# GpSimd multiplies gate and up of the dense layer, from copies that ScalarE makes, under a new table of places

## Chip, cores and metric

One core of one Trainium2 chip. The metric is device microseconds (us) of one execution; the median of three runs of the kernel before is 2081.64 us (2081.26 to 2082.69).

## What is computed

32 sequences of 256 tokens by 128 features, float32, go through four residual blocks, each ended by a layer norm. Cut to what matters:

```python
x = _layernorm(x + _L0_attn_ref(x, ...))   # Mamba-like mixer: conv, selective scan over 16 states, W_out
x = _layernorm(x + _L0_ffn_ref(x, ...))    # 8 gated experts of width 128, all of them computed, weighted per token
x = _layernorm(x + _L1_attn_ref(x, ...))   # linear attention with a decay
x = _layernorm(x + _L1_ffn_ref(x, ...))    # product-key experts, and the dense layer of the change:

def _L1_ffn_ref(hidden_states, Wq, keys, down_embed, up_embed, Wg, Wu, Wd):
    ...   # top 8 keys of each half, top 8 pairs, 8 embeddings for each of 4 heads and each token
    mlp = jax.nn.silu(hidden_states @ Wg.T) * (hidden_states @ Wu.T) @ Wd.T
    return mlp + experts_states
```

## The kernel before

The kernel works on one sequence at a time in four stages: **mixer** (first block), **middle** (the eight experts and the attention), **search** (the key search of the last block) and **picks** (its embeddings, its dense layer, its norm). The stages overlap: while picks works on sequence b, search, middle and mixer already work on later ones. Time is cut into **rounds**, one sequence each, and a round into 48 **slots**. A table (`SCAN`, `TURN`, `MLP_IN`, `COEF`, ...) says at which place of its stage each step stands, and `LEAD` by how many slots a stage runs ahead. `weave` walks the slots and writes each engine's instructions in that order; within a slot the four stages take turns in the order of `PE_ORDER`, `ACT_ORDER` or `DVE_ORDER`, and where a step is written with `yield` they alternate instruction by instruction. GpSimd follows `DVE_ORDER`. Nothing in the table is a time: each engine runs its own list strictly in order and stops only at semaphores. A slot number therefore only fixes what stands before what on one engine.

The steps that the text speaks of, with the names in the traces:

- Mixer: TensorE (PE) writes the convolution (`CONV`, c_ps<-x_t,w_conv), then two projections (`PROJ`, `DT`). ScalarE (ACT) makes the softplus, VectorE (DVE) `delta` and `du`. For each of eight pairs of states ScalarE scales (`FEED`, dBu_t), TensorE transposes (`TURN`, b_ps or c_ps<-ident,dBu_t), VectorE scans (`SCAN`, state<-dA,b_ps or c_ps), and GpSimd (POOL) multiplies by C and adds (`STATE_C`, state_c then y_pair). After the eighth GpSimd adds the halves (y_sum), and TensorE starts `MIX_OUT` (b_ps<-w_out,y_sum).
- Middle: for each expert TensorE multiplies (`EXPERT_IN`, mid<-moe_gu,x_t), ScalarE takes silu (e_silu), VectorE multiplies (e_w), TensorE transposes. The attention's scores are multiplied by decays on VectorE (probs) before TensorE reads them (`ATTEND`, mid<-v,probs).
- Search: `KEYS_TOP` (MAX8 on VectorE, top), `KEYS_NAME` (top_i), `NAME_EXPERTS` (a dozen small operations that end at slot_n), `TO_SLOTS`.
- Picks: `HOT` (hot_hi and hot_lo, float16) and `PICKED` (two multiplications into pick, float16) on VectorE, `SPREAD` on TensorE (pick<-pick,hot_lo), `COEF` on VectorE (dots<-pick,dots), `SUM_EXPERTS` on TensorE (pick_sum<-w_up,dots), whose last one signals `peer_done`. The norm that follows (`PICKS_VAR`) is stats_picks on VectorE and four small operations on GpSimd from minus_mean_picks to shift_picks.
- The dense layer lies in picks: for each of four blocks `MLP_IN` on TensorE makes gate in the left and up in the right half of a bank `pick_ps[j % 2]`, ScalarE takes silu of the left half (m_silu), and `MLP_MUL` on VectorE multiplies it by the right half in PSUM (m_h). The bank is free when m_h is done; blocks 2 and 3 and the first two `SPREAD` steps wait for that.

On GpSimd's list a round is: the attention's norm, pairs 0 and 1, the norm of picks, pairs 2 to 7, y_sum, the norm of the mixer, the norm of the experts.

Of the kernel before, what the change touches and what calls it, by code (L numbers as in the profile page):

```python
# [44 lines left out]
PE_ORDER = ("middle", "search", "picks", "mixer")
ACT_ORDER = ("middle", "mixer", "search", "picks")
DVE_ORDER = ("middle", "mixer", "search", "picks")

CONV = 2
PROJ = 5  # L50
DT = 6
DELTA = 10
DECAYS = 11
SCAN = (19, 20, 22, 27, 28, 34, 35, 38)
TURN = (19, 19, 21, 21, 28, 30, 34, 37)
STATE_C = (22, 22, 28, 28, 32, 34, 45, 45)
# [5 lines left out]
LOGITS = 2
DISTANCES = 5
FALLOFF = 6
WEIGHTS = 5
EXPERT_IN = (7, 9, 12, 16, 20, 24, 24, 26)
EXPERT_ACT = (9, 10, 13, 17, 21, 24, 25, 26)
EXPERT_MUL = (7, 8, 14, 17, 20, 21, 25, 27)
EXPERT_TURN = (10, 14, 17, 20, 22, 25, 26, 28)
EXPERT_OUT = (14, 15, 24, 24, 27, 27, 29, 29)  # L70
MOE_VAR = 34
MOE_NORM = 33
X2_TURN = 34
QKV = 35
SCORES = 45
# [15 lines left out]
PICKED = (9, 25)
SPREAD = (16, 16, 20, 20, 30, 31, 35, 35)
COEF = (22, 22, 22, 25, 30, 32, 33, 37)
SUM_START = (25, 37)
SUM_EXPERTS = (25, 25, 30, 31, 39, 42, 43, 44)
PICKS_VAR = 42
# [1379 lines left out]
```

## Time and profile before

| | us |
|---|---|
| median of 3 runs | 2081.64 (2081.26 to 2082.69) |
| the profiled execution's own time | 2082.86 |
| its span, first to last instruction | 2081.0 |
| TensorE busy in the span | 1881.7 |
| VectorE busy | 1773.2 |
| ScalarE busy | 1298.3 |
| GpSimd busy | 876.7 |
| mean granted TensorE clock | 0.964 |

The profiled execution took 1.2 us more than the median. An engine is busy when an instruction of its own runs; a TensorE instruction's recorded end is modelled and overlaps the next one's start, so for the pace of TensorE and VectorE the distances between starts are read, not durations.

### The profile page before, as it was taken

How to read it: one execution, taken by the hardware profiler on the slowest of the kernel's cores; microseconds unless marked ns; L12 is line 12 of the kernel's file. 1: busy time of each engine (PE TensorE's matmuls, PEld its weight loads, DVE VectorE, ACT ScalarE, POOL GpSimd, SP SyncE). 2: the span in 40 equal slices, each digit the busy share in tenths (PEclk: the TensorE clock that was granted, in tenths of full speed). 3: DMA queues.
4: the chain of work that ended last, by engine and by line, in shares of the span. 5: the costliest groups of instructions: out<-in, count | busy, mean ns of one | idle time of the engine just before them, and what ended most of it. 6: DMA issues, size and time to landing. Idle time of an engine off the chain costs nothing.

```text
span 2081.0 us, 43192 instructions
## 1 busy us (share of the span) xinstructions
PE 1881.7 (90%) x14768; PEld 1611.5 (77%) x14768; DVE 1773.2 (85%) x5975; ACT 1298.3 (62%) x3562; POOL 876.7 (42%) x1036
## 2 busy tenths in 40 slices
PE   4477999999999999999999999999999999998876
PEld 2356788888888888888888888888888888887765
DVE  4246999999999999999999999999999999998774
ACT  4465666776666667766666677666666776663421
POOL 2344355543344555533445555434445554334001
PEclk7687999999999999999999999999999999999898
DMA  6111100111111101111111011111110111110000
GB/s 201 44 44 44 44 32 22 44 47 47 45 47 47 45 8 45 47 47 47 45 47 46 8 44 47 47 47 44 47 47 7 45 46 47 47 42 4 3 4 6
DMA packets 33366, 86.87 MB, mean 42 GB/s; under 512 B 4150, under 2 KB 27772, under 8 KB 28796
## 3 DMA queue, kind: packets, MB, share of 16 engines
q1 hardware_dynamic: 32352, 83.91, 11.0%
q8 instruction: 117, 1.92, 0.4%
q14 instruction: 101, 0.83, 0.1%
q10 hardware_dynamic: 796, 0.22, 0.0%
HBM read 79.40 MB, written 4.72 MB: 40 GB/s over the span
## 4 chain that ended last, share of the span: by engine, by line
PE 70%; DVE 21%; ACT 3%; issue 2%; POOL 1%; DVEq 0%; ACTq 0%; POOLq 0%
PE pick L797 24%; PE mid L797 12%; PE pick_sum L797 9%; PE mid_acc L797 8%; PE c_ps L797 5%; DVE hot_lo L1315 3%; PE b_ps L802 3%; PE b_ps L797 3%; DVE state L1065 3%; PE mid L802 3%; PE c_ps L802 2%; DVE dots L1345 2%; DVE hot_hi L1315 2%; DVE pick L1333 2%; DVE pick L1330 2%
## 5 line engine op out<-in xcount | busy, mean ns | idle before, releaser
L564 POOL TENSOR_TENSOR state_c<-state,c_all 128x512 f32<-128x512 f32 x224 | 371.0, 1656 | 24.8 <-DVE state L1065 24.7
L640 ACT ACTIVATE dBu_t<-du_t,b_tok 128x128 f32<-128x128 f32 x1024 | 315.3, 394 | 1.9 <-DVE hi_names L1423 1.4
L592 POOL TENSOR_TENSOR minus_mean_middle<-zero,mean_var_middle 128x2 f32<-128x2 f32 x64 | 12.5, 195 | 707.0 <-DVE mean_var_middle L1047 707.0
L570 POOL TENSOR_TENSOR y_pair<-y_pair,state_c 128x512 f32<-128x512 f32 x224 | 288.6, 1288 | 17.6
L797 PE MATMUL pick_sum<-w_up,dots 128*128 128x128 f32 x2048 | 271.2, 282 | 6.5 <-DVE dots L1345 6.5
L797 PE MATMUL mid<-moe_gu,x_t 128*128 128x256 f32 x1024 | 264.6, 387 | 0.7 <-ACT e_h L622 0.6
L797 PEld LDWEIGHTS pick_sum<-w_up,dots 128*128 128x128 f32 x2048 | 250.1, 195 | 8.7 <-DVE dots L1345 7.1
L797 PE MATMUL pick<-x_t,w_down 128*128 128x256 f32 x1024 | 246.6, 385 | 7.7 <-ACT dots L759 7.0
L759 ACT ACTIVATE dots<-pick 128x512 f32<-128x512 f32 x256 | 149.7, 599 | 111.8 <-PE pick L797 111.6
L797 PEld LDWEIGHTS pick<-x_t,w_down 128*128 128x128 f32 x1024 | 187.7, 191 | 39.3 <-ACT dots L759 15.5
L1145 DVE SCALAR_TENSOR_TENSOR e_w<-e_silu,w_tok,mid 128x128 f32<-128x128 f32 x512 | 153.7, 342 | 60.7 <-ACT e_silu L711 59.6
L797 PEld LDWEIGHTS mid<-moe_gu,x_t 128*128 128x128 f32 x1024 | 182.4, 193 | 23.5 <-ACT e_h L622 1.6
L1345 DVE TENSOR_TENSOR dots<-pick,dots 128x512 f32<-128x512 f32 x256 | 170.8, 679 | 32.7 <-PE pick L797 32.4
L1065 DVE TENSOR_TENSOR_SCAN state<-dA,b_ps 128x512 f32<-128x512 f32 x128 | 154.9, 1210 | 20.2 <-PE b_ps L802 17.1
L711 ACT ACTIVATE e_silu<-mid 128x256 f32<-128x256 f32 x256 | 97.4, 381 | 115.0 <-PE mid L797 114.6
L684 ACT ACTIVATE dA<-delta 128x255 f32<-128x255 f32 x512 | 163.3, 416 | 1.1 <-DVE delta L1054 1.1
L797 PE MATMUL pick<-pick,hot_lo 128*128 128x64 f16 x4096 | 150.0, 195 | 9.8 <-DVE dots L1345 9.3
L797 PEld LDWEIGHTS pick<-pick,hot_lo 128*128 128x128 f16 x4096 | 144.9, 99 | 17.3 <-DVE dots L1345 10.1
L1065 DVE TENSOR_TENSOR_SCAN state<-dA,c_ps 128x512 f32<-128x512 f32 x128 | 154.7, 1209 | 0.0
L1315 DVE TENSOR_TENSOR hot_lo<-lo_names,lo 128x4096 f16<-128x4096 f16 x64 | 148.4, 2318 | 0.0
L797 PE MATMUL mid_acc<-moe_d,e_h 128*128 128x128 f32 x1024 | 141.5, 276 | 0.0
L797 PEld LDWEIGHTS mid_acc<-moe_d,e_h 128*128 128x128 f32 x1024 | 133.1, 193 | 3.4
(213 smaller groups left out, 4121.6 us busy)
## 6 DMA issues: line engine op xcount, KB each, us to landing
c_all<-c_dram SPq DMA_DIRECT2D x32, 2048.0 KB, 7.2
x_in<-in_x SPq DMA_DIRECT2D x32, 128.0 KB, 2.2
out<-x SPq DMA_DIRECT2D x32, 128.0 KB, 1.8
w_down<-in_down_t SPq DMA_DIRECT2D x1, 1024.0 KB, 7.9
hot_lo<-in_expert_lo SPq DMA_DIRECT2D x1, 1024.0 KB, 7.2
moe_gu<-in_moe_Wg SPq DMA_DIRECT2D x1, 512.0 KB, 4.7
moe_gu<-in_moe_Wu SPq DMA_DIRECT2D x1, 512.0 KB, 6.0
moe_d<-in_moe_Wd SPq DMA_DIRECT2D x1, 512.0 KB, 6.9
```

The costliest lines, as they stand in the source:

```text
L564: pool.tensor_tensor(product, state[:, c % RING], c_all[:, 2 * c:2 * c + 2].rearrange("p n t -> p (n t)"), ALU.mult)\
L570: pool.tensor_tensor(y_pair[:], y_pair[:], product, ALU.add).then_inc(pair_added.sem, 1)
L640: last = act.activation(dBu_t[:, c % 2, n, h], du_t[:, h], ACT.Copy, scale=b_tok[:, h, 2 * c + n:2 * c + n + 1])
L684: act.activation(dA[:, n, 1:T], delta[:, 1:T], ACT.Exp, scale=-float(n + 1))\
L711: act.activation(e_silu[:, e % 2], mid_tiles[e % 2][:, :, 0], ACT.Silu).then_inc(e_silu_ready.sem, 1)
L759: act.activation(dots[:, 2 * c:2 * c + 2], pick_ps[c % 2][:].rearrange("p (a t) -> p a t", a=2), ACT.Silu).then_inc(dots_ready.sem, 1)
L797: return pe.matmul(dst, lhs, rhs, start=start, stop=stop)
L802: last = pe.transpose(dst[:, h * P:(h + 1) * P], x[:, h], ident[:])
L1065: vec.tensor_tensor_scan(state[:, c % RING], dA[:, 2 * c:2 * c + 2].rearrange("p n t -> p (n t)"), scan_ps[c % 2][:], 0.0, ALU.mult, ALU.a ...
L1145: last = vec.scalar_tensor_tensor(e_w[:, e % 2, h], e_silu[:, e % 2, h], w_tok[:, h, e:e + 1], mid_tiles[e % 2][:, h, 1], ALU.mult, ALU.mult)
L1315: vec.tensor_tensor(hot[:].rearrange("p g (n e) -> p g n e", e=2), names[:].rearrange("p (n e) -> p n e", e=2).unsqueeze(1).broadcast_to(m ...
L1345: vec.tensor_tensor(part, cells, part, ALU.mult).then_inc(coef_ready.sem, 1)
```

## The change

VectorE no longer makes the dense layer's product. ScalarE copies the up half out of PSUM behind its silu (m_up), and signals after that; the bank is free then, and TensorE waits for that signal. GpSimd multiplies m_silu and m_up, both in SBUF. m_silu and m_up have two buffers each, so ScalarE's block j waits for GpSimd's product of block j-2. The whole table, `LEAD["search"]` and the three orders are replaced too; two lines of the table stand for all.

```diff
-MLP_IN = (6, 9, 9, 14)
-MLP_MUL = (7, 12, 14, 19)
+MLP_IN = (10, 10, 11, 11)
+MLP_MUL = (12, 12, 16, 20)
...
+        m_up = sb("m_up", [2, T])
...  GpSimd, picks():
+                for j in due(MLP_MUL, slot):
+                    pool.wait_ge(m_silu_ready.sem, m_silu_ready.at(b, j + 1))
+                    if j == 0:
+
+                        pool.wait_ge(peer_done.sem, peer_done.at(b, 0))
+                    pool.tensor_tensor(m_h[:, j], m_silu[:, j % 2], m_up[:, j % 2], ALU.mult).then_inc(m_h_ready.sem, 1)
...  ScalarE, picks():
                 for j in due(MLP_IN, slot):
                     act.wait_ge(mlp_done.sem, mlp_done.at(b, j + 1))
-                    act.activation(m_silu[:, j % 2], pick_ps[j % 2][:, 0:T], ACT.Silu).then_inc(m_silu_ready.sem, 1)
+
+                    act.wait_ge(m_h_ready.sem, m_h_ready.at(b, max(j - 1, 0)))
+                    act.activation(m_silu[:, j % 2], pick_ps[j % 2][:, 0:T], ACT.Silu)
+                    copy(m_up[:, j % 2], pick_ps[j % 2][:, T:2 * T]).then_inc(m_silu_ready.sem, 1)
...  TensorE, spread():
                 if n < 2:
-                    pe.wait_ge(m_h_ready.sem, m_h_ready.at(b, n + 3))
+                    pe.wait_ge(m_silu_ready.sem, m_silu_ready.at(b, n + 3))
...  TensorE, picks(), MLP_IN:
-                        pe.wait_ge(m_h_ready.sem, m_h_ready.at(b, j - 1))
+                        pe.wait_ge(m_silu_ready.sem, m_silu_ready.at(b, j - 1))
...  VectorE, picks():
-                for j in due(MLP_MUL, slot):
-                    vec.wait_ge(m_silu_ready.sem, m_silu_ready.at(b, j + 1))
-                    vec.tensor_tensor(m_h[:, j], m_silu[:, j % 2], pick_ps[j % 2][:, T:2 * T], ALU.mult)\
-                        .then_inc(m_h_ready.sem, 1)
-                    yield
```

VectorE's list of a full round, from the norm of picks (stats_picks) to the first `PICKED` (pick), before:

```order
L1042 BN_STATS stats_picks<-pick_sum 128x6 x2
...
L1182 MAX top<-sim 128x8 x16
L1145 SCALAR_TENSOR_TENSOR e_w<-e_silu,w_tok,mid 128x128 x2
L1065 SCALAR_TENSOR_TENSOR state<-dA,c_ps 128x512
L1193 MAX_INDEX top_i<-top,sim 128x8 x8
L1065 SCALAR_TENSOR_TENSOR state<-dA,b_ps 128x512
L1315 TENSOR_TENSOR hot_hi<-hi_names,hi 128x2048
L1315 TENSOR_TENSOR hot_lo<-lo_names,lo 128x4096
L1145 SCALAR_TENSOR_TENSOR e_w<-e_silu,w_tok,mid 128x128 x2
L1065 SCALAR_TENSOR_TENSOR state<-dA,c_ps 128x512
L1372 TENSOR_TENSOR m_h<-m_silu,pick 128x256
...
L1330 TENSOR_TENSOR pick<-hot_hi,p 128x32x64
```

and now:

```order
L1192 MAX top<-sim 128x8 x8
L1325 TENSOR_TENSOR hot_hi<-hi_names,hi 128x2048
L1155 SCALAR_TENSOR_TENSOR e_w<-e_silu,w_tok,mid 128x128 x2
L1075 SCALAR_TENSOR_TENSOR state<-dA,c_ps 128x512
L1325 TENSOR_TENSOR hot_lo<-lo_names,lo 128x4096
L1075 SCALAR_TENSOR_TENSOR state<-dA,b_ps 128x512
L1155 SCALAR_TENSOR_TENSOR e_w<-e_silu,w_tok,mid 128x128 x4
L1075 SCALAR_TENSOR_TENSOR state<-dA,c_ps 128x512
L1203 MAX_INDEX top_i<-top,sim 128x8 x8
L1192 MAX top<-sim 128x8 x8
L1155 SCALAR_TENSOR_TENSOR e_w<-e_silu,w_tok,mid 128x128 x2
L1203 MAX_INDEX top_i<-top,sim 128x8 x8
```

The same instructions stand between the two ends, less one m_h. hot_hi and hot_lo, which followed each other, are parted by an e_w and a scan, and stand earlier.

TensorE's list from the second transpose of the scan's input (`TURN` 1) to the last `SUM_EXPERTS` (which signals `peer_done`), before:

```order
L802 MATMUL c_ps<-ident,dBu_t 128x128 x4
L802 MATMUL mid_acc<-ident,x 128x128 x2
L797 MATMUL pick_sum<-ident,x_t 128x128
L797 MATMUL pick_sum<-mlp_d,m_h 128x128 x4
L802 MATMUL b_ps<-ident,dBu_t 128x128 x4
L802 MATMUL c_ps<-ident,dBu_t 128x128 x4
L797 MATMUL mid_acc<-w_route,x_t 128x8 x2
L797 MATMUL pick_sum<-w_up,dots 128x128 x8
L797 MATMUL mid<-moe_gu,x_t 128x256 x2
```

and now:

```order
L812 MATMUL mid_acc<-ident,x 128x128 x2
L807 MATMUL pick_sum<-ident,x_t 128x128
L807 MATMUL pick_sum<-mlp_d,m_h 128x128 x4
L812 MATMUL c_ps<-ident,dBu_t 128x128 x4
L812 MATMUL b_ps<-ident,dBu_t 128x128 x4
L807 MATMUL mid_acc<-w_route,x_t 128x8 x2
L807 MATMUL pick_sum<-w_up,dots 128x128 x4
L807 MATMUL mid<-moe_gu,x_t 128x256 x2
L807 MATMUL pick_sum<-w_up,dots 128x128 x12
L812 MATMUL c_ps<-ident,dBu_t 128x128 x4
```

`TURN` 1 now stands behind the residual and dense part of pick_sum, next to `TURN` 2; `TURN` 3 stands behind the last `SUM_EXPERTS`.

GpSimd's list now, from the last pair of states to the norm of the experts:

```order
L565 TENSOR_TENSOR state_c<-state,c_all 128x512
L571 TENSOR_TENSOR y_pair<-y_pair,state_c 128x512
L576 TENSOR_TENSOR y_sum<-y_pair 128x256
L618 TENSOR_TENSOR m_h<-m_silu,m_up 128x256 x2
L581 TENSOR_TENSOR minus_mean_mixer<-zero,mean_var_mixer 128x2
...
L586 TENSOR_TENSOR shift_mixer<-minus_mean_mixer,rstd_mixer 128x2
L618 TENSOR_TENSOR m_h<-m_silu,m_up 128x256 x2
L593 TENSOR_TENSOR minus_mean_middle<-zero,mean_var_middle 128x2
```

The four products are inserted around the norm of the mixer; nothing else on this list changed its order.

## Rows read from the trace of the kernel before

**Rows 1.** Windows: six full rounds; length, busy us of each engine, granted clock.
```profile
1003.28:1359.08 355.80, 341.07 (x2766) 294.86 (x2765) 328.48 (x1116) 240.74 (x666) 164.66 (x192) 1.00 0.11 42
```

**Rows 2.** The line of y_sum in 1000 to 1400: ns min/median/max, first and last start.
```profile
L575 POOL TENSOR_TENSOR y_sum<-y_pair x7: 723/724/725, 1002.6 to 1358.7; 128x256 f32<-128x256 f32 x7
```

**Rows 3.** Waits in 1000 to 1400: us in total, times, longest.
```profile
PE mid L797 <- DVE probs L1154: 4.6, 7, 0.7
PE c_ps L802 <- ACT dBu_t L640: 3.5, 7, 0.5
...
DVE m_h L1372 <- ACT m_silu L763: 3.3, 7, 0.5
...
PE c_ps L802 <- DVE state L1065: 3.2, 7, 0.5
...
PE c_ps L797 <- ACT x_dbl L622: 3.0, 7, 0.4
...
PE b_ps L802 <- DVE du L1057: 1.8, 7, 0.3
```

**Rows 4.** Groups by form: count, busy us, mean ns, idle us before.
```profile
L1372 DVE TENSOR_TENSOR m_h<-m_silu,pick 128x256 f32<-128x256 f32 x128 | 52.2, 409 | 33.1 <-ACT m_silu L763 33.1
...
L763 ACT ACTIVATE m_silu<-pick 128x256 f32<-128x256 f32 x128 | 49.1, 384 | 55.5 <-PE pick L797 55.5
...
L575 POOL TENSOR_TENSOR y_sum<-y_pair 128x256 f32<-128x256 f32 x32 | 23.2, 724 | 2.5
```

**Rows 5.** Timeline of PE, one full round: start, us, and idle before.
```profile
1004.31 0.39 PE L797 MATMUL b_ps<-w_out,y_sum 128*128 128x128 f32 x2
...
1014.92 1.09 PE L797 MATMUL pick<-pick,hot_lo 128*128 128x64 f16 x32
...
1027.96 0.94 PE L797 MATMUL mid<-v,probs 128*128 128x129 f32 x6 [0.65 <-DVE probs L1154]
...
1038.73 1.06 PE L797 MATMUL pick_sum<-w_up,dots 128*128 128x128 f32 x8
...
1063.61 0.39 PE L797 MATMUL b_ps<-w_out,y_sum 128*128 128x128 f32 x2
```

**Rows 6.** Timeline of DVE in the same round.
```profile
1027.35 0.56 DVE L1154 TENSOR_TENSOR probs<-mid_acc,decay 128x384 f32<-128x384 f32 x1 [0.23 <-PE mid_acc L797]
...
1029.40 0.69 DVE L1345 TENSOR_TENSOR dots<-pick,dots 128x512 f32<-128x512 f32 x1 [0.23 <-PE pick L797]
...
1040.58 0.49 DVE L1042 BATCH_NORM_STATS2 stats_picks<-pick_sum 128x6 f32<-128x128 f32 x2
...
1042.00 0.61 DVE L1145 SCALAR_TENSOR_TENSOR e_w<-e_silu,w_tok,mid 128x128 f32<-128x128 f32 x2 [0.53 <-ACT e_silu L711]
...
1054.43 2.29 DVE L1315 TENSOR_TENSOR hot_lo<-lo_names,lo 128x4096 f16<-128x4096 f16 x1
1057.33 0.61 DVE L1145 SCALAR_TENSOR_TENSOR e_w<-e_silu,w_tok,mid 128x128 f32<-128x128 f32 x2 [0.61 <-ACT e_silu L711]
...
1059.72 0.61 DVE L1145 SCALAR_TENSOR_TENSOR e_w<-e_silu,w_tok,mid 128x128 f32<-128x128 f32 x2 [0.34 <-ACT e_silu L711]
...
1062.84 1.22 DVE L1330 TENSOR_TENSOR pick<-hot_hi,p 128x2048 f16<-128x2048 f16 x1
```

**Rows 7.** Timeline of POOL in the same round.
```profile
1041.55 0.19 POOL L606 TENSOR_TENSOR minus_mean_picks<-zero,mean_var_picks 128x2 f32<-128x2 f32 x1 [4.55 <-DVE mean_var_picks L1047]
...
1053.48 4.37 POOL L564 TENSOR_TENSOR state_c<-state,c_all 128x512 f32<-128x512 f32 x1 [0.22 <-DVE state L1065]
1057.93 1.27 POOL L570 TENSOR_TENSOR y_pair<-y_pair,state_c 128x512 f32<-128x512 f32 x1
...
1061.86 0.72 POOL L575 TENSOR_TENSOR y_sum<-y_pair 128x256 f32<-128x256 f32 x1
```

**Rows 8.** Timeline of POOL three rounds later, where the phases differ.
```profile
1233.74 3.20 POOL L570 TENSOR_TENSOR y_pair<-y_pair,state_c 128x512 f32<-128x512 f32 x1
```

**Rows 9.** Timeline of DVE at that moment.
```profile
1232.46 3.35 DVE L1315 TENSOR_TENSOR hot_lo<-lo_names,lo 128x4096 f16<-128x4096 f16 x1
```

More of the change, by code:

```diff
@@ L42 @@
 ROUND = 48
-LEAD = dict(picks=0, search=52, middle=108, mixer=176)
+LEAD = dict(picks=0, search=53, middle=108, mixer=176)
 FIRST_ROUND = (LEAD["mixer"] + ROUND - 1) // ROUND
[L45 to L56, printed above, removed]
@@ L57 @@
-FEED = (11, 17, 18, 18, 22, 27, 32, 35)
-MIX_OUT = 45
-MIX_VAR = 46
-MIX_NORM = 47
[L62 to L75, printed above, removed]
+PE_ORDER = ("search", "mixer", "middle", "picks")
+ACT_ORDER = ("mixer", "search", "picks", "middle")
@@ new lines @@
+DVE_ORDER = ("picks", "middle", "search", "mixer")
+CONV = 5
+PROJ = 7
+DT = 9
+DELTA = 13
+DECAYS = 12
+SCAN = (20, 21, 23, 29, 30, 33, 34, 38)
+TURN = (20, 21, 21, 26, 28, 32, 34, 38)
+STATE_C = (21, 25, 39, 39, 39, 39, 39, 39)
+FEED = (13, 14, 18, 22, 22, 28, 31, 34)
+MIX_OUT = 43
+MIX_VAR = 47
+MIX_NORM = 47
+LOGITS = 1
+DISTANCES = 6
+FALLOFF = 2
+WEIGHTS = 6
+EXPERT_IN = (3, 8, 12, 17, 18, 21, 21, 24)
+EXPERT_ACT = (5, 8, 12, 17, 17, 20, 21, 25)
+EXPERT_MUL = (8, 12, 13, 16, 17, 24, 26, 30)
@@ L76 @@
+EXPERT_TURN = (10, 13, 16, 19, 19, 22, 26, 27)
+EXPERT_OUT = (13, 19, 20, 21, 26, 26, 28, 28)
+MOE_VAR = 35
+MOE_NORM = 34
+X2_TURN = 36
+QKV = 38
+SCORES = 40
 PROBS = 42
-ATTEND = 47
-ATTN_VAR = 45
+ATTEND = 46
+ATTN_VAR = 47
 ATTN_NORM = 47
-SIM = (1, 1, 2, 2)
-KEYS_TOP = (4, 4)
-KEYS_NAME = (6, 12)
+SIM = (2, 3, 4, 5)
+KEYS_TOP = (5, 14)
+KEYS_NAME = (12, 17)
 PAIRS = 24
-NAME_EXPERTS = 30
-TO_SLOTS = 45
-DOTS = (1, 1, 2, 3, 3, 4, 4, 4)
-MLP_IN = (6, 9, 9, 14)
-MLP_MUL = (7, 12, 14, 19)
-HOT = (3, 22)
@@ L91 @@
[L91 to L96, printed above, removed]
+NAME_EXPERTS = 34
+TO_SLOTS = 47
+DOTS = (2, 3, 4, 5, 6, 6, 6, 9)
+MLP_IN = (10, 10, 11, 11)
+MLP_MUL = (12, 12, 16, 20)
+HOT = (1, 28)
+PICKED = (13, 28)
+SPREAD = (12, 13, 15, 22, 30, 33, 34, 35)
+COEF = (16, 25, 26, 28, 31, 35, 36, 37)
+SUM_START = (25, 36)
+SUM_EXPERTS = (26, 26, 29, 32, 37, 41, 41, 41)
+PICKS_VAR = 43
```

## The prediction

> **What bounds the kernel now.** First the windows of six full rounds [rows 1]: TensorE is busy 341.1 of 355.8 us (96%) at full granted clock, VectorE 328.5 (92%), ScalarE 68%, GpSimd 46%. The reader sees two engines nearly full, so the question is which waits join them. Then the length of a round: y_sum starts at 1002.6 and six rounds later at 1358.7 [rows 2], so a round is 59.3 us; TensorE idles 14.7/6 = 2.45 us of it. Third the waits [rows 3], all in seven rounds: TensorE waits 4.6 us for probs, 3.5 for ScalarE's dBu_t, 3.2 for a scan, 3.0 for x_dbl. These are latencies at fixed places, each once per round; with du's 1.8 they make 16.1/7 = 2.3 us. The m_h that is taken away makes VectorE wait 3.3/7 = 0.5 us per round, and no PE wait in this list names m_h. Fourth the timelines, to see which path closes a round. I cut it into three legs at C, where TensorE is through with the convolution (its next row, 1014.92), and S, where stats_picks starts on VectorE (1040.58) [rows 5, 6]:
>
> - from `MIX_OUT` (1004.31) to C: 10.6 us, TensorE's own work;
> - C to S: 25.7 us. ScalarE's softplus, then VectorE without a gap worth the name: delta, NAME_EXPERTS, probs, four COEF, the attention's norm, three scans, TO_SLOTS and the expert weights;
> - S to the next `MIX_OUT` (1063.61): 23.0 us, by TensorE's own work.
>
> Beside the third leg GpSimd goes from the norm of picks (1041.55) through pairs 2 to 7 to the end of y_sum, 1061.86 + 0.72 = 1062.58 [rows 7]. That is 22.0 us after S, and only 1.0 us before TensorE wants it.
>
> **What is taken away.** Four m_h of 0.41 us and their 0.5 us of waiting leave VectorE [rows 3, 4]: 2.1 us per round. But leg two has none of them, and the path of leg three is TensorE's or GpSimd's. They stand in leg three and in the first leg, where VectorE is beside the path. So by themselves they give nothing.
>
> **What is added.** ScalarE: four copies of an m_silu's shape, 0.38 us each [rows 4], 1.5 us per round on an engine at 68%: free at the places where it waits for TensorE. GpSimd: four products of 128x256 with two SBUF operands. The nearest row is y_sum of that shape, 0.72 us [rows 4]; four are 2.9 us on an engine at 46%. From below, VectorE's 0.41 us would be 1.6; from above, one that meets VectorE's float16 work once takes 3.1 us more (below). The first two stand behind y_sum. ScalarE's block 2 waits for the first and block 3 for the second, 0.8 and 1.5 us after y_sum. TensorE needs 1.95 us for `MIX_OUT` and 0.87 for each `MLP_IN`, so it delivers block 2 at about 3.0 us behind y_sum and block 3 at 3.9. Cover: 2.2 us for each. What is queued behind the waiting ScalarE is e_silu of the last expert, which can start only 4.8 us after y_sum. I cost this at nothing; without cover it would be 1.5 us per round.
>
> **What the new table moves.** Leg one: three instead of two of the first `SPREAD` (0.47 each, half of 0.94) and two instead of one `MLP_IN` (0.87) stand between `MIX_OUT` and C: 10.6 + 0.47 + 0.87 = 11.95 us. Leg two: the same VectorE list, but probs and one COEF had to wait 0.23 us each for TensorE [rows 6]. `SCORES` now ends 2.7 us before probs can start, and the COEF stands behind the norm. So 25.7 - 0.46 = 25.2 us.
>
> Leg three by TensorE: I count its stalls over the whole round instead, from the start of one item to the start of the next less its own length. Before: idle 0.66 at probs, 0.50 at `TURN` 1, 0.46 at `TURN` 3, 0.43 at DT and 0.26 at du (rows divided by 7 [rows 3]). Each is 0.17 more in full, because a pair of matmuls is recorded 0.39 long [rows 5] where the next starts 0.22 later: 3.15. `TURN` 2 and PROJ lose 0.3 and 0.15 between starts, which no idle row shows: 3.6 us. Now: PROJ 0.6, because one SPREAD fewer covers ScalarE's silus; DT 0.6 again; du 0.6; probs 0.55; `TURN` 2 0.55 (it waits for scan 0); `TURN` 3 none, since it stands behind 3.6 us of SUM_EXPERTS and EXPERT_IN; 0.3 for the first expert's e_w, which VectorE reaches late; 0.1 elsewhere. Sum 3.3. A round bound by TensorE is then 59.3 - 0.3 = 59.0 us, or 58.7 if I follow the legs instead; I take 58.9.
>
> Leg three by GpSimd: same list from the norm of picks to y_sum. 1062.58 - 1040.58 = 22.0 us, of which 3.1 us is one product that took 4.37 instead of 1.27 [rows 7]. It started at 1053.48, and VectorE's hot_lo ran until 1056.72 [rows 6]: the product ended 1.13 us later, nearly its whole own length, so it stood still while hot_hi and hot_lo ran. The other direction is there as well: when GpSimd had started first, hot_lo took 3.35 us instead of 2.29 and GpSimd's next addition 3.20 instead of 1.27 [rows 8, 9]. So each of the two can hold the other for one whole instruction. The parted hot_hi and hot_lo hold GpSimd for about 1.1 + 2.2 = 3.3 us; no wait for a scan is left (0.2). Leg three is 22.0 + 0.2 - 0.2 = 22.0 at most, 21.9 by my count of starts. GpSimd's round: 11.95 + 25.2 + 21.9 = 59.05 us.
>
> The Trainium skill, "SBUF — State Buffer", section "Who interferes with whom", says that a VectorE instruction with two SBUF inputs and a GpSimd instruction that reads SBUF exclude each other for the whole instruction, whoever issued first. The trace agrees: 4.37 us in one order and 3.35 in the other. By that rule the product moved to GpSimd stays harmless as long as no HOT or PICKED lies on it.
>
> The longer round wins: 59.05 against 59.3, 0.25 us less. Mixer leads picks by 176/48 = 3.7 rounds, so about 28 of 32 rounds have all four stages: 28 x 0.25 = 7 us. Fill and drain I leave at nothing: their chains are the same steps; the dense layer there is 0.4 (copy) + 0.3 (slower product) us longer per block, at most 3 us for a round, against one VectorE item less. Sum: 2082.9 - 7 = 2075.9 in the profiled execution's terms; the median of the runs lay 1.2 below: 2075.
>
> **Rivals.**
>
> *PICKED comes between GpSimd and y_sum (slower).* Before, pick started at 1062.84 [rows 6], 0.26 us after y_sum ended. Now: the same list from S, 22.26 us, less m_h (0.4) and less the three waits for e_silu (0.53 + 0.61 + 0.34) is 20.4 us after S. But hot_hi is asked for at S + 5.7, when by my count GpSimd is in a product until S + 6.2, and hot_lo at S + 8.9, when it is in one until S + 9.85. That makes 21.8. y_sum runs from S + 21.1 to 21.85. Asked for during y_sum, PICKED waits and does no harm; asked for before S + 21.1, its first half (1.13 us) or both go first, and y_sum, `MIX_OUT` and the round are 1.2 to 2.3 us later. It decides at 0.7 us of VectorE time, and is lost if one of the two HOT operations finds GpSimd between instructions. Then 59.05 + 1.15 = 60.2: 28 x 0.9 = 25 us more, 2107; with both halves 61.3, 2138. For it speaks that VectorE has lost an item; against it the two holds. Once there it recurs each round, since both sides hang on S.
>
> *VectorE's freed time all comes back (faster).* Were VectorE's list the bound of the whole round, 28 x (4 x 0.34 between starts + 0.5) = 51 us would go: 2030. For it: VectorE's 92%, and leg two. Against it: no m_h in leg two.
>
> *No change.* The new places gain in the attention and at the scans what they lose at PROJ and in front of C; my two rounds, 58.9 and 59.05, are within 0.4 of 59.3. An error of 0.25 us per round in leg one or two gives 2082.
>
> *A new wait of ScalarE for GpSimd in fill, drain or behind y_sum*, 0.3 to 0.7 us per round: 2090 to 2100. Against it the 2.2 us of cover.
>
> **How the numbers follow.** Forecast (2055 to 2077): 0.42. All freed time: 0.08. No change: 0.15. PICKED before y_sum: 0.25. New wait: 0.10. Hence faster by over 0.2% (4 us, about what a measurement of this kernel can tell) 0.50, same 0.15, slower 0.35. The range goes from 2050, where each TensorE round would be 58.2, to 2125, halfway between one and both halves of PICKED; it leaves out most of the 0.08 and about a third of the 0.25. The forecast's own range is 2055 to 2085.
>
> **What would show it.** In full rounds: y_sum starts 59.05 us apart; TensorE shows a wait of some 0.1 to 0.4 us in front of b_ps<-w_out,y_sum, named y_sum, where before there was none; the wait for dBu_t and one for a scan are gone, that for probs is smaller; VectorE busy about 1.5 us less per round and no shorter round from it. hot_hi or hot_lo longer than 1.2 and 2.3 us confirms the holds. A y_sum that takes 1.9 us or more, or an addition in front of it that does, is the rival. The prediction is wrong if `MIX_OUT` waits over 1 us, if ScalarE's m_silu waits for m_h, or if the round falls under 58.5, which would mean that a VectorE wait that I took as fixed went with the four products.

## The result, and the profile after

The changed kernel takes 2051.95 us (median of 4 runs, 2050.51 to 2052.66), the kernel before 2082.0 on the same chip (2081.26 to 2082.69): ratio 0.9854 [0.9838, 0.9869], 30 us faster. The forecast was 2075, range 2050 to 2125. The direction was right and the range held the time, by 2 us at its lower end; the gain is four times what was forecast.

The first part of the page, to be read against the table of before: TensorE busy 13 us less, VectorE 10 less, ScalarE 31 more, GpSimd 135 more, and the span 31.4 shorter. Neither of the two full engines lost the 31 us in work. VectorE gave up 52.2 us of m_h [rows 4] and is busy only 10.4 less: hot_hi and hot_lo now take 28.8 us more in all, held by GpSimd's work on the states, and PICKED, which meets the dense layer's products, only 2.7 more.

```profile
span 2049.6 us, 43480 instructions
## 1 busy us (share of the span) xinstructions
PE 1868.7 (91%) x14768; PEld 1614.3 (79%) x14768; DVE 1762.8 (86%) x5847; ACT 1328.9 (65%) x3690; POOL 1011.4 (49%) x1164
```

Six full rounds of after, from one end of y_sum to another, in the columns of [rows 1]: 351.93 us in place of 355.80, TensorE busy 97%.

```profile
994.22:1346.15 351.93, 340.28 (x2767) 296.36 (x2766) 327.04 (x1094) 246.12 (x691) 190.40 (x217) 1.00 0.11 42
```

All waits of TensorE's matmuls in 1000 to 1400, against [rows 3]: those for probs, for a scan and for du are gone. New are z (the projection `PROJ` waits for ScalarE's silus) and the middle stage's x_t.

```profile
PE b_ps L812 <- ACT dBu_t L647: 4.0, 7, 0.6
...
PE c_ps L807 <- ACT z L659: 3.2, 7, 0.5
PE c_ps L807 <- ACT x_dbl L629: 3.0, 7, 0.4
...
PE mid_acc L807 <- ACT x_t L629: 2.2, 7, 0.3
```

One round on TensorE (start, us), the answer to [rows 5]: `MIX_OUT` at 1111.97, the convolution's end C at 1123.95.

```profile
1111.97 0.39 PE L807 MATMUL b_ps<-w_out,y_sum 128*128 128x128 f32 x2
...
1120.49 3.62 PE L807 MATMUL c_ps<-x_t,w_conv 128*128 128x256 f32 x16
1123.95 0.63 PE L807 MATMUL pick<-pick,hot_lo 128*128 128x64 f16 x16
```

The same round on VectorE, against [rows 6]: delta at C + 7.14, where before it was C + 7.48; S at 1148.74; hot_hi and hot_lo 1.64 and 2.94 us, both held; and the first pick at 1170.13.

```profile
1131.09 0.42 DVE L1064 TENSOR_TENSOR delta<-dt_pos,dt_soft 128x256 f32<-128x256 f32 x1 [0.18 <-ACT dt_soft L681]
...
1135.47 0.55 DVE L1164 TENSOR_TENSOR probs<-mid_acc,decay 128x384 f32<-128x384 f32 x1
...
1148.74 0.49 DVE L1052 BATCH_NORM_STATS2 stats_picks<-pick_sum 128x6 f32<-128x128 f32 x2
...
1154.36 1.64 DVE L1325 TENSOR_TENSOR hot_hi<-hi_names,hi 128x2048 f16<-128x2048 f16 x1
...
1157.57 2.94 DVE L1325 TENSOR_TENSOR hot_lo<-lo_names,lo 128x4096 f16<-128x4096 f16 x1
...
1170.13 1.21 DVE L1340 TENSOR_TENSOR pick<-hot_hi,p 128x2048 f16<-128x2048 f16 x1
```

And on GpSimd, against [rows 7]: the two additions that start just after, or just before, a HOT operation take 2.13 and 3.20 instead of 1.27, and y_sum ends at 1170.18, 21.4 us after S. The first pick stands 0.05 us inside it. The first product of the dense layer waits 0.53 us for its copy and then lies under PICKED: 2.36 us for what takes 0.72 alone.

```profile
1154.99 2.13 POOL L571 TENSOR_TENSOR y_pair<-y_pair,state_c 128x512 f32<-128x512 f32 x1
...
1158.44 3.20 POOL L571 TENSOR_TENSOR y_pair<-y_pair,state_c 128x512 f32<-128x512 f32 x1
...
1169.45 0.73 POOL L576 TENSOR_TENSOR y_sum<-y_pair 128x256 f32<-128x256 f32 x1
1170.71 2.36 POOL L618 TENSOR_TENSOR m_h<-m_silu,m_up 128x256 f32<-128x256 f32 x1 [0.53 <-ACT m_up L629]
```

**Where the 31.4 us went.** Cut every profiled execution at the starts of the 5th and of the 32nd y_sum: what lies ahead is fill, between them lie 27 rounds, behind them is drain. The legs are medians of 22 rounds. The columns of the second table are the prediction's: from `MIX_OUT` to C, from C to S, from S to the next `MIX_OUT`.

| kernel | fill | 27 rounds | drain | span |
|---|---|---|---|---|
| before | 291.2 | 1601.1 | 188.7 | 2081.0 |
| after | 286.2 | 1588.3 | 175.1 | 2049.6 |
| e1 new table, product on VectorE | 286.3 | 1597.8 | 180.1 | 2064.2 |
| e9 the same, SPREAD moved | 288.5 | 1591.4 | 180.0 | 2059.9 |
| e5 old table, product on GpSimd | 290.9 | 1615.0 | 179.6 | 2085.4 |
| e7 after, SPREAD moved | 286.8 | 1583.3 | 174.4 | 2044.5 |
| e10 e7 and two moves | 287.8 | 1580.6 | 171.6 | 2040.0 |

| kernel | to C | C to S | S to end | round |
|---|---|---|---|---|
| before | 10.61 | 25.66 | 23.02 | 59.29 |
| predicted | 11.95 | 25.2 | 21.9 | 59.05 |
| after | 11.97 | 24.80 | 21.89 | 58.66 |
| e1 | 12.10 | 24.81 | 21.89 | 58.79 |
| e9 | 12.11 | 25.12 | 21.69 | 58.92 |
| e5 | 10.98 | 25.67 | 23.23 | 59.87 |
| e7 | 11.81 | 25.12 | 21.69 | 58.63 |
| e10 | 11.84 | 25.12 | 21.55 | 58.51 |

So the change gained 12.8 us in the full rounds, 13.6 in the drain and 5.0 in the fill. Each row of the table is one profiled execution, and executions of one kernel differ by 2 to 5 us, so differences of 1 or 2 us between rows of the first table are not sure.

### The profile page after: what moved, and what is told of

It reads as the page before. It is cut to its first block, busy times and chain, and to the rows that moved or that the text cites. A ratio compares the mean times of both kernels' runs of the same rounds, so it can differ in the third digit from the quotient of the medians.

```text
span 2049.6 us, 43480 instructions
## 1 busy us (share of the span) xinstructions
PE 1868.7 (91%) x14768; PEld 1614.3 (79%) x14768; DVE 1762.8 (86%) x5847; ACT 1328.9 (65%) x3690; POOL 1011.4 (49%) x1164
## 4 chain that ended last, share of the span: by engine, by line
PE 66%; ACT 21%; issue 4%; DVE 3%; POOL 2%; POOLq 0%; ACTq 0%; DVEq 0%
PE pick L807 24%; PE mid L807 11%; PE mid_acc L807 7%; PE pick_sum L807 7%; PE c_ps L807 7%; ACT dA L691 7%; ACT dBu_t L647 5%; PE b_ps L807 4%; PE mid L812 3%; PE c_ps L812 2%; PE b_ps L812 2%; ACT L676 2%; ACT x L635 1%; POOL y_pair L571 1%; ACT z L659 1%
## 5 line engine op out<-in xcount | busy, mean ns | idle before, releaser
L571 POOL TENSOR_TENSOR y_pair<-y_pair,state_c 128x512 f32<-128x512 f32 x224 | 363.8, 1624 | 17.6
L647 ACT ACTIVATE dBu_t<-du_t,b_tok 128x128 f32<-128x128 f32 x1024 | 319.6, 398 | 4.1 <-DVE hi_names L1428 3.6
L565 POOL TENSOR_TENSOR state_c<-state,c_all 128x512 f32<-128x512 f32 x224 | 287.5, 1284 | 26.8 <-DVE state L1075 26.8
L807 PE MATMUL pick_sum<-w_up,dots 128*128 128x128 f32 x2048 | 262.6, 280 | 1.1 <-DVE dots L1355 1.1
L807 PE MATMUL pick<-x_t,w_down 128*128 128x256 f32 x1024 | 251.6, 385 | 8.7 <-ACT dots L766 7.6
L807 PEld LDWEIGHTS pick_sum<-w_up,dots 128*128 128x128 f32 x2048 | 245.5, 193 | 3.3 <-DVE dots L1355 1.2
L1075 DVE TENSOR_TENSOR_SCAN state<-dA,b_ps 128x512 f32<-128x512 f32 x128 | 153.9, 1202 | 19.1 <-PE b_ps L812 15.4
L618 POOL TENSOR_TENSOR m_h<-m_silu,m_up 128x256 f32<-128x256 f32 x128 | 140.6, 1118 | 60.2 <-ACT m_up L629 59.6
L807 PE MATMUL pick<-pick,hot_lo 128*128 128x64 f16 x4096 | 152.4, 193 | 18.1 <-DVE dots L1355 12.8
L1325 DVE TENSOR_TENSOR hot_lo<-lo_names,lo 128x4096 f16<-128x4096 f16 x64 | 164.6, 2571 | 0.0
```

What stands on the lines that cost most here:

```text
L565: pool.tensor_tensor(product, state[:, c % RING], c_all[:, 2 * c:2 * c + 2].rearrange("p n t -> p (n t)"), ALU.mult)\
L571: pool.tensor_tensor(y_pair[:], y_pair[:], product, ALU.add).then_inc(pair_added.sem, 1)
L618: pool.tensor_tensor(m_h[:, j], m_silu[:, j % 2], m_up[:, j % 2], ALU.mult).then_inc(m_h_ready.sem, 1)
L647: last = act.activation(dBu_t[:, c % 2, n, h], du_t[:, h], ACT.Copy, scale=b_tok[:, h, 2 * c + n:2 * c + n + 1])
L807: return pe.matmul(dst, lhs, rhs, start=start, stop=stop)
L1075: vec.tensor_tensor_scan(state[:, c % RING], dA[:, 2 * c:2 * c + 2].rearrange("p n t -> p (n t)"), scan_ps[c % 2][:], 0.0, ALU.mult, ALU.a ...
```

## Experiments

**e1, the table alone.** The code of before with the whole new table; the products stand on VectorE at the places where ScalarE is through.

```diff
 (code of before, table, LEAD and orders of after)
-MLP_MUL = (12, 12, 16, 20)
+MLP_MUL = (13, 13, 15, 15)
```

> The new table with the product left on VectorE (no m_up, GpSimd has no products); MLP_MUL = (13, 13, 15, 15), so that blocks 0 and 1 stand in front of the first PICKED. Theory A (table for the full rounds, queue for the drain): full rounds stay within 0.2 us of the changed kernel's 58.7 to 58.8, since leg two (convolution to stats_picks) has no m_h and leg three is TensorE's; but the drain (last y_sum to the end) goes back from 175 to 183 to 189 us, because VectorE again stands at m_h with PICKED queued behind it: 2060 to 2066 us. Rival F (freed VectorE time is the gain everywhere): full rounds go back to 59.3, 2075 to 2082. Rival T (table alone does all): 2052.

2065.98 us (2063.65 to 2068.26), ratio 0.9923 [0.991, 0.9937]. The table gives 16 of the 30 us, the product's move 14. The second number is a miss for the prediction, which had the product at nothing. And 9 of the 27 rounds are 1.1 us longer than the others, for which no wait accounts. Windows of such a round (length, busy of each engine, TensorE's granted clock, DMA):

```profile
1070.00:1072.00 2.00, 1.57 (x9) 0.91 (x8) 2.00 (x2) 1.02 (x4) 0.00 (x0) 1.00 0.00 0
1072.00:1074.00 2.00, 2.00 (x12) 2.00 (x12) 2.00 (x2) 1.84 (x3) 0.00 (x0) 0.63 0.03 8
1074.00:1076.00 2.00, 2.00 (x8) 1.59 (x7) 1.83 (x3) 1.58 (x4) 0.00 (x0) 0.51 0.94 393
1076.00:1078.00 2.00, 2.00 (x20) 1.99 (x19) 1.93 (x7) 1.44 (x5) 0.00 (x0) 1.00 1.11 459
```

The granted clock falls from 1.00 to 0.51, that is from 2.4 to 1.2 GHz, for some 3 us and comes back. TensorE's timeline in front of it, and the same instruction one round on at full clock:

```profile
1069.64 0.62 PE L797 MATMUL c_ps<-w_dbl,xs 128*128 128x16 f32 x4 [0.45 <-ACT z L652]
...
1071.41 0.67 PE L797 MATMUL c_ps<-x_dbl,w_dt 64*128 64x256 f32 x2 [0.43 <-ACT x_dbl L622]
...
1072.33 1.72 PE L797 MATMUL pick_sum<-mlp_d,m_h 128*128 128x128 f32 x8
```

```profile
1129.59 0.62 PE L797 MATMUL c_ps<-w_dbl,xs 128*128 128x16 f32 x4 [0.46 <-ACT z L652]
...
1131.35 0.67 PE L797 MATMUL c_ps<-x_dbl,w_dt 64*128 64x256 f32 x2 [0.43 <-ACT x_dbl L622]
...
1132.27 1.06 PE L797 MATMUL pick_sum<-mlp_d,m_h 128*128 128x128 f32 x8
```

Two stalls, at `PROJ` and at DT, stand 1.8 us apart; the same two in the next round bring no dip. The table of before has only the one at DT, and no such round at all. After has 4 of them. They come at regular distances: in e1 mostly every third round, in e8 mostly every second.

**e2, the product alone, first try.** After's code under the table of before.

```diff
 (code of after, table, LEAD and orders of before)
+MLP_MUL = (7, 12, 14, 19)
```

> The old table, orders and LEAD with the product on GpSimd. Its blocks 0 and 1 stand ahead of the last two pairs of states on GpSimd, so y_sum ends 0.7 to 1.4 us later than the 1.0 us of slack. Theory A: full rounds 59.3 to 59.8, drain 8 to 13 us shorter than 188.7: 2070 to 2085 us. Rival F: full rounds 58.8 or less, 2055 to 2065. Rival T: no gain anywhere, 2082 to 2095.

2306.25 us, ratio 1.1075 [1.106, 1.109]: far outside all three expectations. By the old table GpSimd's first two products stand ahead of the last pairs of states, and there it waits for ScalarE's copy, with y_sum and TensorE queued behind it. GpSimd's timeline and TensorE's wait:

```profile
1300.56 1.27 POOL L571 TENSOR_TENSOR y_pair<-y_pair,state_c 128x512 f32<-128x512 f32 x1
1307.23 0.72 POOL L618 TENSOR_TENSOR m_h<-m_silu,m_up 128x256 f32<-128x256 f32 x1 [5.40 <-ACT m_up L629]
1309.18 0.73 POOL L618 TENSOR_TENSOR m_h<-m_silu,m_up 128x256 f32<-128x256 f32 x1 [1.22 <-ACT m_up L629]
```

```profile
PE b_ps L807 <- POOL y_sum L576: 31.3, 6, 5.2
```

It says nothing of the product's worth, only that its place on GpSimd must change with its engine. At this one long stall TensorE's granted clock falls to half, 27 times in the 27 rounds. It also gives the price of one product that nothing holds: 0.72 us.

**e3, the rival of PICKED before y_sum, made to happen.** Eight of VectorE's top_i are moved behind PICKED.

```diff
-KEYS_NAME = (12, 17)
+KEYS_NAME = (12, 19)
```

> The changed kernel with KEYS_NAME = (12, 19): the second top_i (2.1 us) now stands behind PICKED on VectorE, so PICKED is asked for about 2.1 us earlier, 1.4 us before y_sum starts. Port theory (each engine holds the other for a whole instruction): y_sum ends 1.1 to 2.3 us later than S + 21.4, MIX_OUT waits for it by 0.6 to 1.8 us per round, 2068 to 2100 us. Rival (PICKED's two halves leave room, GpSimd gets in between and y_sum is hardly later, or the order on VectorE does not matter): 2050 to 2056 us.

2105.85 us, ratio 1.0111 [1.0096, 1.0127], slower than either expectation; an ordinary round is 60.50 us, 1.8 more, and TensorE waits for y_sum again (10.8 us in seven rounds). In 24 of 27 rounds both halves of PICKED go first: the last addition in front of y_sum takes 3.35 to 3.49 us. In the other three the halves are split, and the second is held itself. GpSimd and VectorE, an ordinary round first:

```profile
1323.77 3.35 POOL L571 TENSOR_TENSOR y_pair<-y_pair,state_c 128x512 f32<-128x512 f32 x1
1327.20 0.72 POOL L576 TENSOR_TENSOR y_sum<-y_pair 128x256 f32<-128x256 f32 x1
```

```profile
1323.63 1.23 DVE L1340 TENSOR_TENSOR pick<-hot_hi,p 128x2048 f16<-128x2048 f16 x1
1324.77 1.22 DVE L1343 TENSOR_TENSOR pick<-hot_hi,p 128x2048 f16<-128x2048 f16 x1
```

and one of the three:

```profile
1142.52 1.59 POOL L576 TENSOR_TENSOR y_sum<-y_pair 128x256 f32<-128x256 f32 x1
```

```profile
1141.23 2.29 DVE L1343 TENSOR_TENSOR pick<-hot_hi,p 128x2048 f16<-128x2048 f16 x1
```

The mechanism is as the prediction had it. Its price is not: y_sum ends 2.1 us later (S + 23.57), as for both halves, and the round grows by 1.8, since TensorE came 0.44 us behind y_sum's end in after. The prediction's 2107 was for one half, and that 2105.85 lies near it is chance: 8 rounds dip, and the drain is 15 us shorter than the one it reckoned with. In after it did not happen: over 26 rounds the pick starts 0.46 us or more behind the start of y_sum.

**e4, the wait for dBu_t.** ScalarE scales the first pair of states behind its ninth dA.

```diff
+                        if n == 8:
+                            scan_input(b, 0)
                 for c in due(FEED, slot):
-                    scan_input(b, c)
+                    if c > 0:
+                        scan_input(b, c)
```

> The changed kernel with ScalarE's FEED 0 after the ninth of the sixteen dA exponentials instead of after the last: 2.2 us earlier. If TensorE's own list bounds leg three, the 0.57 us wait for dBu_t (0.74 in full) in front of TURN 0 goes; stats_picks stays where VectorE puts it, and MIX_OUT starts up to 0.4 us earlier after it, until y_sum's end at S + 21.44 holds it: 58.3 us per round, 2040 to 2046 us. If VectorE's leg two and a fixed TensorE path behind it bound the round, no change: 2050 to 2054.

2052.85 us, ratio 0.9862 [0.9847, 0.9877]: no change against after (0.9854). The 0.57 us in front of `TURN` 0 went, and 0.54 came in front of `TURN` 2, whose weight load waits for VectorE's scan (5.2 us in seven rounds): that transpose needs the first scan's buffer. Leg two is still 24.80, so it is closed by VectorE's list, whatever ScalarE does.

**e5, the product alone, mended.** Table of before, after's division of the work, but four buffers (the silu is written into m_h itself) and the first products behind y_sum. ScalarE never waits for GpSimd within a sequence.

```diff
-MLP_MUL = (7, 12, 14, 19)
+MLP_MUL = (13, 13, 14, 19)
-        m_up = sb("m_up", [2, T])
+        m_up = sb("m_up", [4, T])
-                    pool.tensor_tensor(m_h[:, j], m_silu[:, j % 2], m_up[:, j % 2], ALU.mult).then_inc(m_h_ready.sem, 1)
+                    pool.tensor_tensor(m_h[:, j], m_h[:, j], m_up[:, j], ALU.mult).then_inc(m_h_ready.sem, 1)
```

> The old table, orders and LEAD, with the product on GpSimd behind y_sum (MLP_MUL = (13, 13, 14, 19)), silu written into m_h and m_up in four buffers, so that ScalarE never waits for GpSimd. Theory A now in numbers: full rounds stay at 59.2 to 59.3 us (the freed VectorE time is not on the path of the old table) without clock dips; the drain is 5 to 9 us shorter than 188.7: 2072 to 2078 us. Rival F (the freed time shortens the full rounds): 58.6 or less, under 2062. Rival (product alone gives nothing): 2081 to 2084.

2086.83 us, ratio 1.0022 [1.0013, 1.0031]: slower by 4.6 us, and outside all three expectations. The drain gained 9.1 us and the ordinary round lost 0.58, 0.37 of it in leg one. The second mean_var_mixer starts 3.37 us behind `MIX_OUT` in both kernels, but in 18 of 22 rounds GpSimd's rstd_mixer then takes 1.08 to 1.11 us instead of 0.70, beside VectorE's pair, an addition that reads two operands from SBUF. Before, an m_h and its wait of 0.48 us stood in front of pair, and kept it off: pair started when rstd_mixer had ended. So here it is the product's absence on VectorE that costs. The mixer's norm is 0.4 us late, and TensorE's transpose of it waits. GpSimd's and VectorE's rows:

```profile
1014.82 1.10 POOL L583 TENSOR_TENSOR rstd_mixer<-var_eps_mixer,minus_half 128x2 f32<-128x2 f32 x1
```

```profile
1014.82 0.75 DVE L1211 TENSOR_TENSOR pair<-top 128x256 f32<-128x256 f32 x2
```

The 0.21 us in leg three come from ScalarE's copies: a copy of an expert's h (e_h) stands behind the second silu and its m_up, starts 0.74 us behind the transpose that it reads instead of 0.48, and TensorE's next expert waits for it on the weight load, where before there was no wait.

```profile
1008.72 0.73 PEld L806 LDWEIGHTS mid<-moe_gu,x_t 128*128 128x128 f32 x4 [0.34 <-ACT e_h L628]
```

**e6, the products behind PICKED.** e1 with its first two products on VectorE behind PICKED, to see whether they cost by standing in front of it.

```diff
-MLP_MUL = (13, 13, 15, 15)
+MLP_MUL = (14, 14, 15, 15)
```

> The first experiment with one place changed: MLP_MUL = (14, 14, 15, 15), so that on VectorE the first PICKED stands ahead of the products of blocks 0 and 1. Queue theory: in the drain VectorE no longer stands at m_h with PICKED behind it, and the drain goes from 180.2 to 175 to 177 us; full rounds 58.8 to 59.2, as block 2's MLP_IN may wait for the product: 2058 to 2068 us. Rival (the drain depends on VectorE's time alone, not on its order): drain stays at 180.

2068.16 us, ratio 0.9931 [0.9918, 0.9945], drain 179.9: no gain over e1. That form of the explanation, a queue in front of PICKED, fell. 6 rounds dip.

**e7, one of the two stalls covered.** The third SPREAD goes behind the convolution and ahead of `PROJ`, where it covers ScalarE's silus.

```diff
-SPREAD = (12, 13, 15, 22, 30, 33, 34, 35)
+SPREAD = (12, 13, 22, 22, 30, 33, 34, 35)
```

> The changed kernel with SPREAD = (12, 13, 22, 22, ...): the third SPREAD stands behind the convolution, where it covers ScalarE's two silus, so the stall in front of PROJ (0.46 us idle, 0.63 in full) shrinks to about 0.15. Dip theory (TensorE's granted clock falls to half for about 2 us behind DT in 5 of 27 full rounds, 1.1 us each, because two stalls, PROJ and DT, follow each other there): no dips, and ordinary rounds of 58.2 to 58.6: 2035 to 2047 us. Rival (the dips come from elsewhere, a DMA or DT's own stall, as before the change): dips stay; ordinary rounds 58.2 to 58.65: 2040 to 2053.

2046.52 us (2046.30 to 2049.39), ratio 0.9833 [0.982, 0.9847]. No round dips any more, and the 27 rounds take 5.0 us less though the ordinary round is nearly the same (58.63 against 58.66). The dips cost after 4.3 of these 5.0 us (4 rounds, 1.1 each). Inside the round the move shifts the legs: with two SPREADs behind the convolution again, a COEF on VectorE waits 0.69 us for one of them, delta is back at C + 7.48 and leg two 0.32 longer, which legs one and three give back.

```profile
1003.80 1.29 DVE L1355 TENSOR_TENSOR dots<-pick,dots 128x512 f32<-128x512 f32 x2 [0.69 <-PE pick L807]
```

**e8, e4 and e7 together, with a later COEF** and ScalarE's copy of x1 ahead of the attention's norm.

```diff
 (e4, and)
-SPREAD = (12, 13, 15, 22, 30, 33, 34, 35)
-COEF = (16, 25, 26, 28, 31, 35, 36, 37)
+SPREAD = (12, 13, 22, 22, 30, 33, 34, 35)
+COEF = (16, 25, 26, 28, 31, 35, 37, 37)
+                    if b > 0:
+                        attention_out(b - 1)
```

> A version meant to beat both: the changed kernel with FEED 0 early, SPREAD 2 behind the convolution, scan 0 ahead of the seventh COEF, and ScalarE's copy of x1 (which TensorE's router waits for) ahead of the attention's norm. If the full round is the path convolution, softplus, VectorE to scan 0, TURN 2 and then TensorE's own list to MIX_OUT: the 0.32 us wait at the router and up to 0.6 us at TURN 2 go, the round falls to 57.9 to 58.3 until y_sum holds it: 2025 to 2040 us. Rival (y_sum or VectorE's leg to stats_picks holds the round): 2040 to 2050.

2064.8 us (2064.14 to 2069.74), ratio 0.9924 [0.991, 0.9937]: slower than e4, e7 and both expectations. The moved COEF made a new stall of TensorE 1.7 us behind the one at `TURN` 2, and 6 rounds dip there, 16 us later in the round than in e1. TensorE's timeline and its granted clock:

```profile
674.74 0.63 PE L819 MATMUL b_ps<-ident,dBu_t 128*128 128x128 f32 x4 [0.54 <-ACT dBu_t L647]
...
676.47 1.79 PE L814 MATMUL pick_sum<-w_up,dots 128*128 128x128 f32 x8 [0.76 <-DVE dots L1362]
678.06 1.91 PE L814 MATMUL mid<-moe_gu,x_t 128*128 128x256 f32 x4
```

```profile
676.00:678.00 2.00, 1.53 (x8) 0.70 0.00 0
678.00:680.00 2.00, 2.00 (x8) 0.50 0.04 8
680.00:682.00 2.00, 2.00 (x18) 0.94 0.00 0
```

The DMA queues are nearly idle there (0.04), so these dips are none of theirs.

**e9, e1 without dips.** e7's SPREAD in e1, to price the product under the new table cleanly.

```diff
 (e1, and)
-SPREAD = (12, 13, 15, 22, 30, 33, 34, 35)
+SPREAD = (12, 13, 22, 22, 30, 33, 34, 35)
```

> The first experiment's kernel (new table, the product on VectorE) with the third SPREAD step moved behind the projection, as in the seventh. It isolates the product under a table in which TensorE no longer dips. In the first experiment 9 of 27 full rounds were 1.1 us longer by the dips, the drain took 180.1 us and the product, against the changed kernel, cost 9.5 us in the 27 full rounds and 5 us in the drain. Theory (dips are a tax of two stalls of 0.6 us close together, and beside them the product on VectorE costs 0.15 us per ordinary round at most plus about 5 us of drain, where VectorE sets the rounds alone): no long rounds, ordinary round 58.65 to 58.85, 27 rounds 1584 to 1589, drain 179 to 180, in all 2052 to 2056; against 2046.5 of the seventh kernel the product is then worth 6 to 9 us, most of it in the drain. Rival (the product on VectorE by itself lengthens full rounds, the dips had little to do with it): 27 rounds 1593 or more, 2060 to 2066.

2059.7 us (2057.75 to 2061.66), ratio 0.9893 [0.9878, 0.9908]. No round dips, and the drain is as expected, but the ordinary round (58.92) and the 27 rounds (1591.4) lie above the theory's bounds. Against e7 the product on VectorE costs 0.30 us in every round, all of it in leg one. TensorE's transpose of the normed mixer output, in e9 (`MIX_OUT` at 1114.70) and in e7 (at 991.33):

```profile
1122.21 0.41 PE L802 MATMUL b_ps<-ident,x_in 128*128 128x128 f32 x2 [0.45 <-ACT x L628]
```

```profile
998.54 0.41 PE L812 MATMUL b_ps<-ident,x_in 128*128 128x128 f32 x2 [0.15 <-ACT x L635]
```

And why x is late: VectorE in e9, where two m_h and their waits (0.17 and 0.44 us) stand ahead of PICKED, and two more between PICKED and the mixer's mean. In e7 stats_mixer starts 2.92 us after `MIX_OUT`, here 4.08. Only 0.30 of these 1.16 us reach TensorE, because in e7 GpSimd's norm is through about 1 us before ScalarE's own list comes to x.

```profile
1118.45 0.41 DVE L1372 TENSOR_TENSOR m_h<-m_silu,pick 128x256 f32<-128x256 f32 x1
1118.78 0.49 DVE L1042 BATCH_NORM_STATS2 stats_mixer<-b_ps 128x6 f32<-128x128 f32 x2
1119.18 0.40 DVE L1372 TENSOR_TENSOR m_h<-m_silu,pick 128x256 f32<-128x256 f32 x1
```

**e10, e8 with COEF back in its place.**

```diff
 (e8, and)
-COEF = (16, 25, 26, 28, 31, 35, 37, 37)
+COEF = (16, 25, 26, 28, 31, 35, 36, 37)
```

> The eighth experiment's kernel with COEF back in its place: so the changed kernel plus three moves, FEED 0 behind the ninth dA, ScalarE's copy of x1 ahead of the attention's norm, and the third SPREAD behind the projection. In the eighth, SUM_EXPERTS waited 0.76 us for dots directly behind a stall of 0.54 us, and in 6 rounds the clock halved right behind the two and the round took 1.65 us more. Theory (the pair of stalls was made by the COEF that moved): no wait of pick_sum for dots above 0.3 us, no round over 59.5, ordinary round 58.6, drain 172 to 175: 2043 to 2048, level with the seventh kernel. If the drain keeps the eighth's 171.9, it is the fastest so far. Rival (the early FEED or the order of the copies makes the pair of stalls): some rounds still 60.5, 2055 to 2065.

2042.02 us (2041.87 to 2044.25), ratio 0.9814 [0.9801, 0.9828]: no dips, ordinary round 58.51, drain 171.6, by the ratios about 8 us under the changed kernel and the lowest of all, though the interval touches e7's. It beat its own expectation by 1 us. The COEF had made e8's second stall.

**The sum.** From before over e9 and e7 to after, by the medians' ratios (times 2082): the new table with the third SPREAD moved, -22.3 us (e9); the product's move under it, -12.5 (e7); the third SPREAD's place in the changed kernel, with the dips that it brings, +4.4 (after). The profiled spans give -21.1, -15.4 and +5.1; the middle one is the larger because e9's profiled execution was its slowest and e7's its fastest. The order of the steps matters: under the old table the product's move alone costs 4.6 us (e5).

## Why the prediction was right in direction and wrong in size

- **Leg one, 11.95: right** (11.97), by two table moves counted in TensorE's own items.
- **Leg two, 25.2: the term was mis-sized.** It took 24.80. The two waits of 0.23 us at probs and COEF went as predicted, and a little more (delta to S is 18.18 before and 17.65 after). The other 0.34 us lies in front of delta: before, VectorE came late to it, since a COEF waited 0.74 us for a SPREAD that TensorE makes behind the convolution, and one more COEF stood ahead of PICKED. In after neither is so, and delta waits 0.18 us for ScalarE; in e7, where the first is back, the 0.34 is back too. I had taken this piece as ScalarE's softplus in both tables.
- **Leg three, GpSimd 21.9 and TensorE close behind: the order was wrong, by little.** y_sum ends at S + 21.4; TensorE arrives at S + 21.89 by its own list and waits for nothing. GpSimd's two holds came where they were predicted, at 0.86 and 1.93 us in place of 1.1 and 2.2. TensorE's stalls were to fall from 3.6 to 3.3 us; in fact its idle rows fell from 16.1/7 = 2.3 to 12.4/7 = 1.8. The waits for du, for probs and for e_w that I carried over leave no idle row of the matmuls (on the weight load du still has 1.7 us and e_w 2.2 in seven rounds), and one for the middle's x_t that I did not list is there. The forecast of a `MIX_OUT` that waits 0.1 to 0.4 us for y_sum was wrong.
- **Rounds.** 28 x 0.25 = 7 us was forecast. 0.63 us per ordinary round would be 17 in 27 rounds; the dips, which no full round of before shows, took 4 back (4 rounds, 1.1 each): 12.8. That the range of 2050 to 2125 held the time is luck: its lower end stood for rounds of 58.2 us with nothing from fill and drain, and the rounds took 58.66.
- **"Fill and drain I leave at nothing": the step that failed most.** They gave 18.6 of 31.4 us. The argument, that their chains are the same steps, looked at TensorE's and ScalarE's chain and not at who waits in line. In the second last round of the drain, which lost 4.2 us, TensorE and VectorE are both 75 to 81% busy, in before as in after, and wait for each other in turn. Windows of before and of after, VectorE's waits in before, and a row of TensorE there:

```profile
1989.32:2035.17 45.85, 34.43 (x269) 27.59 (x270) 35.21 (x121) 12.49 (x22) 1.23 (x4) 0.89 0.01 4
```

```profile
DVE m_h L1372 <- ACT m_silu L763: 4.4, 2, 2.2
```

```profile
2009.11 1.11 PE L797 MATMUL pick<-x_t,mlp_g 128*128 128x256 f32 x2 [3.56 <-DVE m_h L1372]
```

```profile
1963.29:2004.97 41.68, 31.35 (x271) 25.00 (x270) 33.58 (x118) 13.60 (x26) 5.81 (x8) 0.96 0.02 4
```

  VectorE stood at m_h waiting for ScalarE, and TensorE then stood at the last `MLP_IN` waiting for the m_h that VectorE makes behind PICKED. The runs divide the drain's 13.6 us: the table gives 8.7 (e9) and the product 5.6 (e7 against e9), less 0.7 for the third SPREAD's place; the product alone, in the old table, gives 9.1 (e5). A second thing moves with it: TensorE's mean granted clock in the drain is 0.87 before, 0.89 in e9, 0.91 in e5 and 0.92 in e7 and after, and behind the stall of 3.56 us the same `MLP_IN` matmuls take 1.11 us instead of 0.60. How much of the gain is VectorE's list and how much the clock that the shorter stalls leave up was not separated, nor which moves of the table do their part. In the fill the table's part is 2.7 to 4.9 us, and its moves were not separated either.
- **"By themselves they give nothing": wrong.** The prediction said that in leg one VectorE is beside the path. It is not: `MIX_OUT`, stats_mixer, GpSimd's norm, ScalarE's x and TensorE's transpose form a chain that ends just where TensorE wants it, and a product on VectorE inside it costs 0.30 us a round (e9). In the old table taking the product out costs 0.37 in the same chain, by the pair that then meets rstd_mixer, and ScalarE's copies, costed at nothing, cost 0.21 (e5). In after rstd_mixer takes 0.70 us in every full round.
- **The rivals.** PICKED before y_sum (0.25): not here, but its mechanism stands (e3), with both halves in front and a round 1.8 us longer. The pick was to be asked for at S + 21.8 and came at S + 21.39, y_sum was to start at S + 21.1 and did at S + 20.71: both 0.4 early, so the margin of 0.7 was right, though by two errors that cancel. The Trainium skill, "SBUF — State Buffer", section "Who interferes with whom", has the two engines exclude each other for whole instructions; e3's addition of 3.35 us, its y_sum of 1.59 and its pick of 2.29 agree. All freed time comes back (0.08): in the full rounds no, 0.30 of 2.1 us; in the drain much of it. No new wait of ScalarE appeared in full rounds: the 2.2 us of cover held.

## What to carry to other kernels

Price an edit in three parts, full rounds, fill and drain, and ask in each who sets the pace there: an instruction that waits in an in-order list can cost nothing while another engine is the bound, and much once it isn't. Walk every chain that re-enters the bound engine, the short norms too, before calling an engine "beside the path". When places are chosen anew, look at the granted clock behind each stall of TensorE: two stalls next to each other cost more here than their sum, and moving ready work between them paid 4 to 5 us.
